# A three-block expert-layer kernel whose blocks close without GpSimd's drain instruction

## The chip, the cores and the metric

One core of one Trainium2 chip runs the whole program. The metric is the device time of one execution in microseconds (us). Three runs of the kernel before gave 1415.16, 1413.69 and 1415.35 us; their median is 1415.16 us. Engine names are those of the profile: PE is TensorE (PEld its weight loads), DVE is VectorE, ACT is ScalarE, POOL is GpSimd, SP is SyncE. A name with a q behind it (POOLq, SPq) is the sequencer of that engine, which runs waits, branches, register work and barriers.

## The reference, cut to what matters

```python
# first layer: a graph layer over a dense 10000 x 10000 adjacency
h = item_feat @ W_item.T + b_item
x = x + relu(adj @ h + layernorm(x) @ W_user.T + b_user)
# second layer: 8 experts, top 1, capacity C = 1563 rows each
t = layernorm(x); probs = softmax(t @ gate_w + gate_b)
idx = argmax(probs); prb = probs[idx]
pos = running count of the tokens before it that chose the same expert
kept = pos < C
buf[idx, pos] = t                       # rows past C are dropped
y = (relu(buf @ w1 + b1) @ w2 + b2)[idx, pos] * prb * kept
x = x + nan_to_num(y, nan=0, posinf=1e4, neginf=-1e4)
```

The inputs are 10000 tokens of width 128, and 8 experts with a hidden width of 512.

## The kernel before, in words

The program is three blocks, one behind the other. Each is opened by a plain `nc.Block()` (L185 in `stream`, L784 in `experts`, L1080 in `guard`), in which every engine has its own straight list of instructions. A block closes when the Python context that holds it is left, so the profile puts the closing instructions on the lines that call the three functions: L1141 for `stream`, L1143 for `experts`, L1145 for `guard`.
**Block one, `stream` (L1141).** The adjacency is streamed in 20 tiles of 500 users. Each number is split into a high and a low part on ACT (L259) and DVE (L377), and PE multiplies three products (L594 to L596). Behind each tile DVE finds each token's expert and its slot, and GpSimd scatters the tile's rows to the buffer `slots` in HBM by four indirect DMAs (`scatter`, L678): 80 in all. After its last scatter GpSimd waits until all 80 have landed (L688 and L689). SP, after the last tile, issues eight DMAs that fill the unused tails of the experts' regions (`fill_tails`, L237); each address is loaded from a tile first (L236).

**Block two, `experts` (L1143).** For each of 8 experts SP loads 14 blocks of 112 rows from `slots`, PE multiplies them with the two weight matrices, and DVE forms the result rows (L924). GpSimd writes the rows to `out` by indirect DMAs, one for each block of 112 rows (`write`, L1038): 112 in all. Rows without a token carry an index past the end and are skipped. At the end GpSimd waits until all 112 have landed; that is the loop

```python
for i in range(NATS):
    pool.wait_ge(written[i], len(range(i, E, NATS)) * (16 * BLOCKS))
```

at L1050 and L1051. DVE and PE meanwhile count results that are not finite, and leave a flag in `not_finite`.

**Block three, `guard` (L1145).** Every engine but ACT loads the flag (L1074) and branches past the repair loop if it is zero (L1075). GpSimd adds one to a semaphore first (L1118). With these inputs the repair loop is not entered, so the block is a load, a branch and the closing barrier, which is the program's end.

The semaphore increment that tells of a landed write is attached to the indirect DMA; the drain is not what tells any engine that a row has been written.

Of the kernel before, what the change touches and what calls it, by code (L numbers as in the profile page):

```python
# [57 lines left out]
def build(nc, adj_main, adj_rest, x, item_t, const, weights, w1, w2, out):  # L58
# [13 lines left out]
    def wait_alone(engine, semaphore, value):  # L72

        if type(value) is not int:
            engine.compute_val(value)
        engine.wait_ge(consts_in, 32)  # L77
        engine.wait_ge(semaphore, value)  # L78

    def stream(ctx, cst, wgt):  # L80
# [101 lines left out]
            v, b = divmod(order(u, c) - ring, FULL)  # L182
            return v * CHUNKS + b + 1

        block = ctx.enter_context(nc.Block())  # L185

        @block.sync
        def _(sp):
# [502 lines left out]
    def experts(ctx, cst, wgt):  # L691
# [89 lines left out]
            else:  # L781
                behind(e, q, g, DOWN_LAG + 1, do)

        block = ctx.enter_context(nc.Block())  # L784

        @block.sync
        def _(sp):
# [265 lines left out]
    def guard(ctx, cst):  # L1053

        def sb(name, shape, dt=f32):
            return ctx.enter_context(nc.sbuf_tensor(name, shape, dt))

        yb = sb("yb", [P, ROWS])
        row = sb("row", [ROWS, W])  # L1060
        y = sb("y", [ROWS, D])
        above = sb("above", [ROWS, D])
        below = sb("below", [ROWS, D])
        less = sb("less", [ROWS, D])
        finite = sb("finite", [ROWS, D], i32)
        fixed = sb("fixed", [ROWS, D])
        ps = ctx.enter_context(nc.psum_tensor("ps", [ROWS, D], f32))
        loaded, turned, guarding, rewritten, block_free = [
            ctx.enter_context(nc.semaphore(n)) for n in ("loaded", "turned", "guarding", "rewritten", "block_free")]
        STEPS = 5  # L1070

        def every(engine, body):

            flag = engine.value_load(not_finite[0:1, 0:1])  # L1074
            with engine.If(flag > 0):  # L1075
                with engine.Fori(0, E) as e:
                    with engine.Fori(0, BLOCKS) as b:
                        body(e, b, e * BLOCKS + (b + 1))

        block = ctx.enter_context(nc.Block())  # L1080

        @block.sync
        def _(sp):
            def body(e, b, k):
                sp.wait_ge(block_free, k)
                sp.dma_start(yb[:], y_all[e, :, bass.ds(b * ROWS, ROWS)]).then_inc(loaded, 16)
                page = sp.value_load(page_i[0:1, e, bass.ds(b, 1)], min_val=0, max_val=EMPTY)
                sp.dma_start(row[:], slots[bass.ds(page, ROWS), :]).then_inc(loaded, 16)
            every(sp, body)

        @block.tensor
        def _(pe):
            def body(e, b, k):
                pe.wait_ge(loaded, k * 32)
                nc.tensor.transpose(ps[:], yb[:], cst[:, IDENT:IDENT + P]).then_inc(turned, 1)
            every(pe, body)

        @block.vector
        def _(dve):
            def body(e, b, k):  # L1100
                def step(i, instruction):
                    instruction.then_inc(guarding, 1)
                    wait_alone(dve, guarding, k * STEPS + (i - STEPS))

                wait_alone(dve, turned, k)
                step(1, nc.vector.tensor_scalar(y[:], ps[:], row[:, PROB:PROB + 1], None, ALU.mult))
                nc.vector.tensor_scalar(above[:], y[:], 0.0, 1e4, ALU.is_gt, ALU.mult)
                nc.vector.tensor_scalar(below[:], y[:], 0.0, 1e4, ALU.is_lt, ALU.mult)
                step(2, nc.vector.tensor_tensor(less[:], y[:], y[:], ALU.subtract))
                nc.vector.tensor_scalar(finite[:], less[:], 0.0, None, ALU.is_equal)  # L1110
                step(3, nc.vector.tensor_tensor(fixed[:], above[:], below[:], ALU.subtract))
                step(4, nc.vector.copy_predicated(fixed[:], finite[:], y[:]))
                step(5, nc.vector.tensor_tensor(fixed[:], fixed[:], row[:, 0:D], ALU.add))
            every(dve, body)

        @block.gpsimd
        def _(pool):
            pool.sem_inc(block_free, 1)  # L1118

            def body(e, b, k):  # L1120
                wait_alone(pool, guarding, k * STEPS)
                nc.gpsimd.indirect_dma_start(out, bass.IndirectOffsetOnAxis(ap=row[:].bitcast(i32)[:, TOKEN:TOKEN + 1], axis=0),
                                             fixed[:], None, bounds_check=T - 1, oob_is_err=False).then_inc(rewritten, 16)
                wait_alone(pool, rewritten, k * 16)
                pool.sem_inc(block_free, 1)
            every(pool, body)

    with ExitStack() as ctx:
        not_finite = ctx.enter_context(nc.sbuf_tensor("not_finite", [1, 1], i32))
        consts_in = ctx.enter_context(nc.semaphore("consts_in"))  # L1130
        w1r_0 = ctx.enter_context(nc.sbuf_tensor("w1r0", [P, F], f32))
        w2r_0 = ctx.enter_context(nc.sbuf_tensor("w2r0", [P, FC, D], f32))
        w_first = ctx.enter_context(nc.semaphore("w_first"))
        pay = [ctx.enter_context(nc.sbuf_tensor(f"pay{i}", [TP, TJ, W], f32)) for i in range(2)]
        x1_stored = [ctx.enter_context(nc.semaphore(f"x1_stored{i}")) for i in range(2)]
        page_i = ctx.enter_context(nc.sbuf_tensor("page_i", [1, E, BLOCKS], i32))
        pages_ready = ctx.enter_context(nc.semaphore("pages_ready"))
        tails_set = ctx.enter_context(nc.semaphore("tails_set"))
        cst = ctx.enter_context(nc.sbuf_tensor("cst", [P, CONST_W], f32))
        wgt = ctx.enter_context(nc.sbuf_tensor("wgt", [P, WEIGHT_W], f32))  # L1140
        with ExitStack() as inner:  # L1141
            stream(inner, cst, wgt)
        with ExitStack() as inner:  # L1143
            experts(inner, cst, wgt)
        with ExitStack() as inner:  # L1145
            guard(inner, cst)
# [51 lines left out]
```

## Time and profile before

| | |
|---|---|
| median of three runs | 1415.16 us |
| lowest, highest of them | 1413.69, 1415.35 us |
| the profiled execution's own time | 1414.9 us |
| its span, first to last instruction | 1413.1 us |
| so around the span | 1.8 us |

The profile's span begins with the first instruction of the program and ends with the last. Times of day in the rows below count from its start. A row of an instruction on a source line gives its count, the shortest, median and longest duration in ns, and the start of the first and of the last in us.

### The profile page before, as it was taken

Reading aid. Unit: us, or ns where it says so; the run is one execution under the profiler, and the core shown is the slowest. Engines: PE = TensorE matmul, PEld = TensorE weight load, DVE = VectorE, ACT = ScalarE, POOL = GpSimd, SP = SyncE. Lnnn points to the kernel's source line nnn. Section 1 sums busy time; section 2 is a strip of 40 time slices with the busy share of each in tenths; the row PEclk is TensorE's granted clock in tenths of the full one; section 3 lists DMA queues with packets and bytes.
Section 4 is the critical chain, followed back from the end, with each engine's and each line's share of the span. In section 5 each row is a group of like instructions: output and inputs, shape, how many; then the busy total and the mean of one; then the engine's idle time right before and its main releaser. Section 6 shows DMA issues by size and latency. Waiting matters only on the chain. (4 is left out here: it accounts for less than half of the span.)

```text
span 1413.1 us, 19307 instructions
## 1 busy us (share of the span) xinstructions
PE 1343.4 (95%) x6308; PEld 1103.4 (78%) x6308; DVE 1204.1 (85%) x2126; ACT 1016.1 (72%) x1241; POOL 246.8 (17%) x198
## 2 busy tenths in 40 slices
PE   7999999999999999999999999999999993599993
PEld 5778888888888888888888888888888883588882
DVE  5779999999999999999999999999999994356652
ACT  4667777787887777778877877788777772466661
POOL 0000101101101011011010110110101102066764
PEclk9999999999999999999999999999999996699997
DMA  8999999999999999999999999999999993666530
GB/s 287 289 318 389 368 368 386 366 374 386 359 392 364 369 386 362 371 391 360 384 369 356 381 371 365 386 361 381 372 369 373 361 366 85 172 164 192 146 107 26
DMA packets 174944, 458.16 MB, mean 324 GB/s; under 512 B 26789, under 2 KB 68057, under 8 KB 174844
## 3 DMA queue, kind: packets, MB, share of 16 engines
q1 hardware_dynamic: 161020, 445.06, 87.0%
q0 software_dynamic: 13824, 11.88, 2.9%
q8 instruction: 50, 0.82, 0.2%
q14 instruction: 50, 0.41, 0.1%
HBM read 429.28 MB, written 32.45 MB: 327 GB/s over the span
## 5 line engine op out<-in xcount | busy, mean ns | idle before, releaser
L377 DVE TENSOR_TENSOR a_lo<-raw,a_hi 128x1000 fp32r<-128x1000 f32 x780 | 899.8, 1194 | 48.9 <-ACT a_hi L259 42.1
L259 ACT ACTIVATE a_hi<-raw 128x1000 fp32r<-128x1000 f32 x780 | 795.5, 1037 | 174.1 <-PE acc L596 170.6
L594 PE MATMUL acc<-a_hi,h_hi 128*128 128x500 f32 x1560 | 624.8, 401 | 0.4 <-DVE a_lo L377 0.2
L595 PE MATMUL acc<-a_lo,h_hi 128*128 128x500 f32 x1560 | 607.8, 390 | 0.0
L596 PE MATMUL acc<-a_hi,h_lo 128*128 128x500 f32 x1560 | 606.6, 389 | 0.0
L594 PEld LDWEIGHTS acc<-a_hi,h_hi 128*128 128x128 f32 x1560 | 293.9, 188 | 61.3 <-issue 4.7
L596 PEld LDWEIGHTS acc<-a_hi,h_lo 128*128 128x128 f32 x1560 | 293.8, 188 | 59.7
L595 PEld LDWEIGHTS acc<-a_lo,h_hi 128*128 128x128 f32 x1560 | 293.8, 188 | 59.1 <-issue 4.4
L678 POOL DMA_INDIRECT slots<-pay,slot_i x80 | 130.6, 1632 | 966.5 <-DVE slot_i L501 892.7
L1038 POOL DMA_INDIRECT out<-nat x112 | 115.0, 1027 | 89.1 <-DVE nat L924 63.5
L851 ACT ACTIVATE hr<-ps,wgt 128x336 f32<-128x336 f32 (+1 forms) x128 | 68.8, 589 | 11.6 <-PE ps L984 10.5
L900 DVE TENSOR_TENSOR xl<-ps_x,xh 128x448 fp32r<-128x448 f32 (+1 forms) x32 | 18.1, 566 | 68.4 <-ACT xh L843 68.4
L860 ACT ACTIVATE yt<-ps_y,wgt 128x448 f32<-128x448 f32 (+1 forms) x32 | 18.8, 588 | 55.1 <-issue 31.8
L982 PE MATMUL ps<-xh,w1h 128*128 128x336 f32 (+1 forms) x128 | 47.4, 371 | 0.0
L1002 PE MATMUL ps_y<-hr,w2r 128*128 128x336 f32 (+1 forms) x128 | 47.3, 492 | 0.0
L924 DVE SCALAR_TENSOR_TENSOR nat<-ps_o,nat 112x128 f32<-112x128 f32 x112 | 31.7, 344 | 16.4 <-PE ps_o L1011 16.4
L984 PE MATMUL ps<-xh,w1l 128*128 128x336 f32 (+1 forms) x128 | 44.6, 348 | 0.0
L983 PE MATMUL ps<-xl,w1h 128*128 128x336 f32 (+1 forms) x128 | 44.5, 347 | 0.0
L967 PE MATMUL ps_x<-cst,nat 112*128 112x112 f32 x112 | 17.1, 271 | 28.1 <-DMA nat<-slots 28.1
L291 ACT ACTIVATE xn2t<-ps_x 128x500 f32<-128x500 f32 x20 | 11.8, 591 | 41.6 <-PE ps_x L626 41.6
L252 ACT ACTIVATE h_hi<-ps_h 128x256 fp32r<-128x256 f32 (+1 forms) x40 | 15.3, 382 | 34.7 <-PE ps_h L578 34.5
L967 PEld LDWEIGHTS ps_x<-cst,nat 112*128 112x128 f32 x112 | 14.2, 148 | 30.2 <-DMA nat<-slots 28.6
(115 smaller groups left out, 899.2 us busy)
## 6 DMA issues: line engine op xcount, KB each, us to landing
raw<-adj_main SPq DMA_DIRECT2D x780, 500.0 KB, 5.8
nat<-slots SPq DMA_DIRECT2D x16, 451.5 KB, 4.7
nat<-slots SPq DMA_DIRECT2D x16, 338.6 KB, 5.6
early<-item_t SPq DMA_DIRECT2D x39, 128.0 KB, 3.1
xin<-x_in SPq DMA_DIRECT2D x20, 224.0 KB
out<-pay SPq DMA_DIRECT2D x20, 224.0 KB
slots<-early SPq DMA_DIRECT2D x9, 451.5 KB, 5.3
y_all<-yt SPq DMA_DIRECT2D x16, 224.0 KB
```

The lines of the kernel that those rows point to most:

```text
L259: nc.scalar.activation(a_hi[n % SPLIT][:], raw[n % RAW][:], ACT.Copy).then_inc(hi_ready, 1)
L377: nc.vector.tensor_tensor(a_lo[n % SPLIT][:], raw[n % RAW][:], a_hi[n % SPLIT][:].bitcast(f32), ALU.subtract).then_inc(lo_ready, 1)
L594: nc.tensor.matmul(acc[par][:], wh, hi, start=(t == 0), stop=False)
L595: nc.tensor.matmul(acc[par][:], wh, lo, start=False, stop=False)
L596: last = nc.tensor.matmul(acc[par][:], wl, hi, start=False, stop=False)
L678: nc.gpsimd.indirect_dma_start(slots, bass.IndirectOffsetOnAxis(ap=slot_i[v % 2][:, j:j + 1], axis=0), pay[v % 2][:, j, :], None, bounds_c ...
L851: nc.scalar.activation(hr[(e * G + g) % 3][:, f, 0:n], ps_1[f][:, 0:n], ACT.Relu, bias=b1_of(e, f)).then_inc(relu_done, 1)
L982: nc.tensor.matmul(o, wh, xh[q][:, c0:c0 + n], start=True, stop=False)
L983: nc.tensor.matmul(o, wh, xl[q][:, c0:c0 + n], start=False, stop=False)
L984: nc.tensor.matmul(o, wl, xh[q][:, c0:c0 + n], start=False, stop=True).then_inc(up_made, 1)
L1002: last = nc.tensor.matmul(o, w2r[e % 3][:, f, :], hr[(e * G + g) % 3][:, f, 0:n], start=(f == 0), stop=(f == FC - 1))
L1038: nc.gpsimd.indirect_dma_start(out, bass.IndirectOffsetOnAxis(ap=token, axis=0), row[:, 0:D], None, bounds_check=T - 1, oob_is_err=False). ...
```

## The change

All three blocks are opened with `no_gpsimd_drain=True`. The closing barrier of each stays, and GpSimd takes part in it as before, but without the DRAIN ahead of it. The waits of GpSimd on `scattered` (L688, L689) and on `written` (L1050, L1051) are not touched. Nothing else differs.

```diff
@@ stream @@
-        block = ctx.enter_context(nc.Block())
+        block = ctx.enter_context(nc.Block(no_gpsimd_drain=True))
@@ experts @@
-        block = ctx.enter_context(nc.Block())
+        block = ctx.enter_context(nc.Block(no_gpsimd_drain=True))
@@ guard @@
-        block = ctx.enter_context(nc.Block())
+        block = ctx.enter_context(nc.Block(no_gpsimd_drain=True))
```

## Rows read from the trace of the kernel before

**Rows 1.** The page's head and busy times of the engines, whole span.

```profile
span 1413.1 us, 19307 instructions
...
PE 1343.4 (95%) x6308; PEld 1103.4 (78%) x6308; DVE 1204.1 (85%) x2126; ACT 1016.1 (72%) x1241; POOL 246.8 (17%) x198
```

**Rows 2.** The chain that ended last, in time order: start us, us, what; its end.

```profile
1399.86 0.94 POOL out L1038
```

**Rows 3.** Busy us of the engines by stretch, end of the span.

```profile
core 0: us, PE busy (x) PEld busy (x) DVE busy (x) ACT busy (x) POOL busy (x), PEclk, DMA share, GB/s
...
1400.00:1401.00 1.00, 0.00 (x0) 0.00 (x0) 0.00 (x0) 0.00 (x0) 0.81 (x1) 0.50 0.02 1
...
1405.00:1408.00 3.00, 0.00 (x0) 0.00 (x0) 0.00 (x0) 0.00 (x0) 0.00 (x0) 0.50 0.00 0
1408.00:1411.00 3.00, 0.00 (x0) 0.00 (x0) 0.00 (x0) 0.00 (x0) 0.00 (x0) 0.50 0.00 0
```

**Rows 4.** Instructions on L1051, GpSimd's waits for the written rows.

```profile
L1051 POOLq EVENT_SEMAPHORE  x2: 17/30/43, 1395.6 to 1402.0; - x2
```

**Rows 5.** Instructions on L1143, the closing of block two.

```profile
L1143 POOLq EVENT_SEMAPHORE  x2: 17/17/17, 1411.4 to 1411.5; - x2
...
L1143 PEldq DRAIN  x1: 240/240/240, 1394.2 to 1394.2; - x1
...
L1143 DVEq DRAIN  x1: 179/179/179, 1394.4 to 1394.4; - x1
L1143 POOLq COMPARE_BRANCH  x1: 38/38/38, 1402.0 to 1402.0; - x1
L1143 POOLq DRAIN  x1: 9199/9199/9199, 1402.2 to 1402.2; - x1
```

**Rows 6.** Waits of SP's sequencer: who, for whom, us in total, times, longest.

```profile
SPq L1143 <- PEq L1143: 17.4, 1, 17.4
...
SPq L1141 <- PEq L1141: 0.2, 1, 0.2
```

**Rows 7.** DMA traffic of all queues from 1402 to 1413 us.

```profile
DMA packets 0, 0.00 MB, mean 0 GB/s; under 512 B 0, under 2 KB 0, under 8 KB 0
```

**Rows 8.** Instructions on L1141, the closing of block one.

```profile
L1141 POOLq EVENT_SEMAPHORE  x2: 17/17/17, 1203.3 to 1203.4; - x2
...
L1141 POOLq DRAIN  x1: 716/716/716, 1201.2 to 1201.2; - x1
...
L1141 SPq DRAIN  x1: 7/7/7, 1203.3 to 1203.3; - x1
```

**Rows 9.** Instructions on L1145, the closing of block three.

```profile
L1145 POOLq EVENT_SEMAPHORE  x2: 17/17/17, 1412.9 to 1413.0; - x2
...
L1145 POOLq DRAIN  x1: 46/46/46, 1412.4 to 1412.4; - x1
...
L1145 DVEq DRAIN  x1: 63/63/63, 1412.8 to 1412.8; - x1
```

**Rows 10.** GpSimd's indirect DMAs on L678 and L1038, all of them.

```profile
L678 POOL DMA_INDIRECT slots<-pay,slot_i x80: 1187/1627/2055, 155.2 to 1195.6; - x80
...
L1038 POOL DMA_INDIRECT out<-nat x112: 939/945/1526, 1238.0 to 1399.9; - x112
```

**Rows 11.** The same on L1038, the first 13 and the last 13.

```profile
L1038 POOL DMA_INDIRECT out<-nat x13: 941/958/1526, 1238.0 to 1255.4; - x13
...
L1038 POOL DMA_INDIRECT out<-nat x13: 941/945/1088, 1384.7 to 1399.9; - x13
```

**Rows 12.** Instructions on L1193, ahead of block one.

```profile
L1193 POOLq INC_SWDGE_SEM  x1: 31/31/31, 0.1 to 0.1; - x1
```

**Rows 13.** GpSimd's waits for DVE from 1290 to 1401 us: total, times, longest.

```profile
POOL out L1038 <- DVE nat L924: 15.1, 19, 1.5
```

## The prediction

> **What bounds the kernel now.** I read the page's head first. PE is busy 95% of the span and GpSimd (POOL) 17% [rows 1]. From that alone a change on GpSimd would be worth nothing, since an engine that is idle five sixths of the time hides its own overhead. But a share is a mean over stages, and this change sits at three points only, the closings of the blocks. So the next view is the end of the chain that ended last. It closes with an indirect write of GpSimd that starts at 1399.86 us and takes 0.94 us [rows 2], that is, until 1400.8 us. The span ends at 1413.1 us [rows 1]. The reader should stumble here: 12.3 us at the end belong to no busy engine. The table by stretch confirms it: one instruction in 1400 to 1401, and from 1405 to 1411 all five engines at 0.00 [rows 3].
>
> Register, wait and drain instructions do not count as busy, so the view to open is the list of instructions on the source lines of the closings. GpSimd's wait for the written rows passes at 1402.0 us [rows 4]. Its branch to the closing starts at 1402.0, its DRAIN starts at 1402.2 us and takes 9199 ns, and the barrier's first GpSimd instruction follows at 1411.4 us [rows 5]. The other engines are long there: DVE's drain starts last, at 1394.4 us, and takes 179 ns, so it ends at 1394.6 us [rows 5]. SP, which waits in the barrier, shows a wait of 17.4 us in one piece [rows 6]. That view names PE's sequencer as what it waited for; since PE's drain lasted from 1394.2 us for 240 ns [rows 5], PE had long been done, and it was GpSimd. For 9.2 us, then, the whole chip waits for one instruction.
>
> **What the drain is doing in that time.** It is not waiting for the rows: the semaphore wait ahead of it had passed [rows 4], and from 1402 to 1413 us no packet of any queue moves, which excludes data, late landings and instruction loading alike [rows 7]. It is some work or wait inside GpSimd that the profile does not name. Spread over the 112 writes of the block [rows 10] it is 9199 / 112 = 82 ns each. I take this as a size only; the drain of block one doesn't follow it, since 80 scatters stand ahead of it [rows 10] and it takes 716 ns [rows 8], 9 ns each.
>
> The Trainium skill, page "PSUM — Partial Sum Buffer", section "Engine vs sequencer instructions", says that a drain waits for the engine to go fully idle. By that rule alone a drain behind finished writes would be about as short as block three's 46 ns, and the change would be worth nothing (1415.2 us); the 9199 ns after the last visible work disagree, and the row decides the sum.
>
> **The change part by part.** Three instructions go; nothing is added or moved, and no DMA is issued differently.
>
> Block one. GpSimd's drain starts at 1201.2 us and ends at 1201.9 us. SP, still issuing the fills of the tails, reaches its own drain at 1203.3 us, and GpSimd's barrier instruction starts at 1203.3 us too [rows 8]. SP waits 0.2 us there [rows 6], so SP ends this closing. Without the drain GpSimd waits 0.7 us longer for SP. Worth: 0.0. Cover: 1203.3 - 1201.9 = 1.4 us of SP's issuing; were that gone, the drain would have been worth its 0.7 us at most.
>
> Block two. The barrier can open when the last of the five is there. Without the drain GpSimd stands at its barrier instruction where the drain now starts, 1402.2 us instead of 1411.4 us: 9.2 us. What is late next is GpSimd itself, through its wait for the written rows, 7.6 us behind DVE (1402.2 - 1394.6), so nothing else takes the place of the drain. The whole 9.2 us lies on the path.
>
> Block three. GpSimd's drain takes 46 ns from 1412.4 us; DVE's starts at 1412.8 us and takes 63 ns, and GpSimd's barrier instruction stands at 1412.9 us [rows 9]. DVE is last; GpSimd's drain is hidden by 0.4 us. Worth: 0.0. That holds if what GpSimd does there (a semaphore increment, a register load, a branch) doesn't have to wait for the work that the drain did. These are sequencer instructions, and no GpSimd engine instruction follows the last write; so I take no delay.
>
> Sum: 0.0 + 9.2 + 0.0. The profiled execution's own time is 1414.9 us, its span 1413.1 us; 1414.9 - 9.2 = 1405.7 us, with a span of 1403.9 us. The median of the runs, 1415.16 us, lies 0.3 us above the profiled execution; against it the sum is 1406.0 us. I forecast 1405.9 us, 0.65% faster.
>
> The one cost that the trace cannot show is what becomes of the drain's work when nobody drains. From below it is nothing (never done in the timed part). From above it is 82 ns for each of all 192 writes, 15.7 us. I take nothing: after the last write there is no GpSimd engine instruction left inside the span to pay it, and within a block the writes do not get dearer as undrained ones pile up. The first 13 writes of block two have a median of 958 ns, the last 13, with some hundred undrained ones ahead of them, 945 ns [rows 11].
>
> **The rivals.**
>
> *It moves behind the program (0.11).* If the work must be done by the time the run counts as finished, the 9.2 us leave the span but not the time. The profile shows 1.8 us around the span now, so something does run there. Against it: those 1.8 us hold no sign of such a walk. Time: 1415.2 us, up to 0.7 us more if block one's work comes along. The Trainium skill, page "VectorE: DVE Perf Modes", section "The DRAIN you can't avoid", says that the runtime puts short drains of its own on all five engines around a kernel. By that rule one of them could inherit the wait; no row here shows it.
>
> *It grows and is paid elsewhere (0.06): slower.* If the work is charged per write since the last drain, and some other instruction has to do it (INC_SWDGE_SEM at the program's start, 31 ns now [rows 12], or one behind the end), it covers 192 writes instead of 112, since block one's drain no longer clears the first 80. At 82 ns each that is 15.7 us in place of 9.2, so 1415.2 + 6.5 = 1421.7 us. It decides from the point where the price per write passes 9.2 / 192 = 48 ns. Against it: block one's 80 cost 9 ns each, not 82.
>
> *The queue of undrained writes fills up in block two (0.05).* Up to 112 writes without a drain are shown to work at full speed [rows 10, 11]; 192 are not shown. If the first 80 then have to be cleared while block two writes, at 82 ns each, 6.6 us come onto GpSimd. From 1290 us on it waits 15.1 us for DVE, in 19 pieces of at most 1.5 us [rows 13]; an early stall disappears there (1405.9 us), a late one leaves 9.2 - 6.6 = 2.6 us of gain, 1412.6 us.
>
> **How the numbers follow.** My forecast gets 0.78: the place, the length and the lateness of everything else come from rows, and only the fate of the drain's work is open. 0.2% of the time, 2.8 us, is about what a measurement of this kernel can tell from no change. Faster by more than that: the forecast and half of the third rival, 0.80. Within it: the first rival and the other half, 0.14 rounded. Slower: the second, 0.06. The forecast's own range is 1404.2 to 1407.6 us, 1405.9 with the 1.7 us by which the three runs differ (1413.69 to 1415.35) to both sides; it holds some 0.75. To leave out no more than 2 in 10 the range must reach through the third rival to the first, 1415.4 us; the second stays outside.
>
> **What would show it.** In the changed profile: no DRAIN of GpSimd on the three closings; on block two's, the barrier's first GpSimd instruction at about 1402.2 us; SP's wait there 17.4 - 9.2 = 8.2 us; a span of about 1403.9 us, with 1.8 us around it still. Block one's closing should stand at 1203.3 us as now, and block three should last 1.5 us from barrier to barrier (1411.5 [rows 5] to 1413.0 [rows 9]). The forecast is wrong if the span shrinks and the time around it grows by the same (first rival), if GpSimd's first instruction or the time around the span takes over 10 us (second), or if writes of L1038 show lengths far above 1526 ns (third), or if some other GpSimd instruction ahead of the barrier takes the 9.2 us.

## The result, and the profile after

The changed kernel takes 1407.07 us in the median of six runs (1405.72 to 1408.13), the kernel before 1414.76 us in six runs (1413.69 to 1416.61). The ratio is 0.9942 with a 95% interval of 0.9932 to 0.9952. On 1414.76 us that is a gain of 8.2 us, with an interval of 6.8 to 9.6 us; the two medians themselves lie 7.7 us apart. The forecast was 9.2 us, to 1405.9 us. The profiled execution of the changed kernel took 1406.22 us with a span of 1404.4 us, so the time around the span is 1.8 us, as before.

The head of the page of the changed kernel, which answers to [rows 1]:

```profile
span 1404.4 us, 19316 instructions
...
PE 1342.2 (96%) x6308; PEld 1102.2 (78%) x6308; DVE 1204.0 (86%) x2126; ACT 1016.6 (72%) x1241; POOL 246.8 (18%) x198
```

The busy times are those of before to within 1.2 us; the engines do the same work. There are nine instructions more. Where they come from stands in the list of instructions on the closing of block two, L1143, which answers to [rows 5]:

```profile
L1143 ACTq EVENT_SEMAPHORE  x2: 17/17/17, 1392.7 to 1402.8; - x2
L1143 SPq EVENT_SEMAPHORE  x2: 17/17/17, 1394.7 to 1402.8; - x2
L1143 PEldq EVENT_SEMAPHORE  x2: 51/51/51, 1395.0 to 1402.8; - x2
L1143 DVEq EVENT_SEMAPHORE  x2: 21/21/21, 1395.1 to 1402.8; - x2
L1143 POOLq EVENT_SEMAPHORE  x2: 17/17/17, 1402.7 to 1402.8; - x2
...
L1143 DVEq DRAIN  x1: 179/179/179, 1394.9 to 1394.9; - x1
L1143 POOLq COMPARE_BRANCH  x1: 33/33/33, 1402.5 to 1402.5; - x1
```

GpSimd has no DRAIN here; its barrier instruction follows its branch within 0.2 us, at 1402.7 us instead of 1411.4 us [rows 5].
SP's waits in the barriers, which answer to [rows 6]:

```profile
SPq L1143 <- PEq L1143: 8.1, 1, 8.1
...
SPq L1145 <- PEq L1145: 1.0, 1, 1.0
...
SPq L1141 <- PEq L1141: 0.2, 1, 0.2
```

SP waits 8.1 us at the end of block two where it waited 17.4 us; 8.2 us had been forecast. At block one's end it waits 0.2 us in both.

The span shrank by 8.7 us and not by 9.2 us in these two executions because GpSimd came to the end of its writes later. This is its wait for them, on L1051 (compare [rows 4]):

```profile
L1051 POOLq EVENT_SEMAPHORE  x2: 17/30/43, 1395.9 to 1402.4; - x2
```

1402.4 us against 1402.0 us is within the variation from one execution to the next: in the five kernels below that only leave out drains, or add a fill behind the last write, the same row lies between 1400.7 and 1402.6 us.

Block one's closing and block three's, as far as they answer to [rows 8, 9]:

```profile
L1141 POOLq EVENT_SEMAPHORE  x2: 17/17/17, 1203.2 to 1203.3; - x2
...
L1141 SPq DRAIN  x1: 7/7/7, 1203.1 to 1203.1; - x1
```

```profile
L1145 POOLq EVENT_SEMAPHORE  x2: 17/17/17, 1404.2 to 1404.3; - x2
...
L1145 DVEq DRAIN  x1: 73/73/73, 1404.1 to 1404.1; - x1
```

Block one ends with SP, as before. Block three lasts from 1402.8 to 1404.3 us from barrier to barrier, 1.5 us as before. And the rows that would have shown a rival, the instruction at the program's start [rows 12] and the writes of block two [rows 10]:

```profile
L1193 POOLq INC_SWDGE_SEM  x1: 31/31/31, 0.1 to 0.1; - x1
```

```profile
L1038 POOL DMA_INDIRECT out<-nat x112: 936/942/1523, 1238.8 to 1400.3; - x112
```

Both are unchanged: the writes took 939/945/1526 ns before [rows 10].

### The profile page after: what moved, and what is told of

It reads as the page before. It is cut to its first block and busy times, and to the rows that moved or that the text cites. A ratio compares the mean times of both kernels' runs of the same rounds, so it can differ in the third digit from the quotient of the medians.

```text
span 1404.4 us, 19316 instructions
## 1 busy us (share of the span) xinstructions
PE 1342.2 (96%) x6308; PEld 1102.2 (78%) x6308; DVE 1204.0 (86%) x2126; ACT 1016.6 (72%) x1241; POOL 246.8 (18%) x198
## 5 line engine op out<-in xcount | busy, mean ns | idle before, releaser
L678 POOL DMA_INDIRECT slots<-pay,slot_i x80 | 130.6, 1632 | 966.5 <-DVE slot_i L501 892.6
L1038 POOL DMA_INDIRECT out<-nat x112 | 114.9, 1026 | 90.1 <-issue 70.5
```

Of the source, the lines that this page charges most:

```text
L678: nc.gpsimd.indirect_dma_start(slots, bass.IndirectOffsetOnAxis(ap=slot_i[v % 2][:, j:j + 1], axis=0), pay[v % 2][:, j, :], None, bounds_c ...
```

## The experiments

That the time fell does not yet say what the drain did with its 9.2 us, nor which of the three removals mattered. Three theories were set against each other. A: a drain does work that is owed for each write, and if one drain is left out, the next one pays. B: something goes on by itself for a fixed time behind the last write, and a drain only waits for it to end. C: the wait belongs to the place at the end of block two.

**Only block two without the drain.**

```diff
 experts:
-        block = ctx.enter_context(nc.Block())
+        block = ctx.enter_context(nc.Block(no_gpsimd_drain=True))
```

> Only block two closes without GpSimd's drain; blocks one and three keep theirs. Block three's drain then stands 1.4 us behind the place of the one removed. Theory A (the drain does work that is owed for each write, and the next drain pays it): block three's drain takes about 9.2 us, the time stays at that of the kernel before (ratio 0.999 to 1.001). Theory B (something goes on by itself for a fixed time behind the last write, and the drain only waits for its end): block three's drain takes 9.2 - 1.4 = 7.8 us, ratio about 0.999. Theory C (the wait belongs to the place, at the end of block two): block three's drain stays at 46 ns, ratio about 0.994 as with all three removed.

Measured: ratio 0.9997 (0.9987 to 1.0006). The wait for the written rows, the list on block three's closing, L1145, and SP's waits:

```profile
L1051 POOLq EVENT_SEMAPHORE  x2: 17/30/43, 1396.3 to 1402.6; - x2
```

```profile
L1145 POOLq DRAIN  x1: 9194/9194/9194, 1403.8 to 1403.8; - x1
L1145 DVEq DRAIN  x1: 63/63/63, 1404.2 to 1404.2; - x1
```

```profile
SPq L1145 <- PEq L1145: 9.6, 1, 9.6
SPq L1143 <- PEq L1143: 8.1, 1, 8.1
```

The removed drain's whole time is back one block later: 46 ns became 9194 ns, and SP waits in block three's barrier instead. It began 1.2 us behind the wait for the written rows (1402.6 to 1403.8 us), where the removed one began 0.2 us behind it (1402.0 to 1402.2 us, [rows 4, 5]). That is 1.0 us later, and it wasn't shorter for it, so nothing had gone on by itself. Theory A stands; B and C fall.

**Blocks one and two without it, and block one alone.** The same edit in two blocks, and in `stream` alone.

> Blocks one and two close without GpSimd's drain, block three keeps it. Theory A: block three's drain pays for 192 writes, 9.9 us if block one's part is 0.7 us (ratio about 1.000), 15.7 us if it is 82 ns for each (ratio 1.004). Theory B: 7.8 us, ratio 0.999. Theory C: 46 ns, ratio 0.994.

> Only block one closes without GpSimd's drain. Block two's drain then has 192 writes ahead of it instead of 112. At 82 ns for each write it would take 15.7 us and the time would grow by 6.5 us (ratio 1.0046). If block one's 0.7 us is simply added, it takes 9.9 us (ratio 1.0005). If what counts is block two's writes alone, or a time, it stays at 9.2 us (ratio 1.000).

Measured: 1.0000 (0.9991 to 1.0010) and 1.0001 (0.9991 to 1.0010). The drain that is left, first of the kernel without those of blocks one and two, then of the one without block one's:

```profile
L1145 POOLq DRAIN  x1: 9544/9544/9544, 1402.9 to 1402.9; - x1
```

```profile
L1143 POOLq DRAIN  x1: 9544/9544/9544, 1400.9 to 1400.9; - x1
```

With 192 writes ahead of it, a drain takes 0.35 us more than with 112. That is neither 82 ns for each of the 80 scatters (6.6 us) nor the 0.7 us of block one's drain.

**Blocks two and three without it.** The edit in `experts` and `guard`; block one's drain stays.

> Blocks two and three close without GpSimd's drain, block one keeps it. If the gain of the change is the drain behind the last write and whatever drain would come after it, and block one's is hidden, the ratio is 0.994 (0.993 to 0.995) as with all three removed. If leaving out block one's drain has a part in the gain or costs something, the ratio differs from that by more than 0.001.

Measured: 0.9932 (0.9918 to 0.9946), 1406.16 us. Block one's drain is there and takes 724 ns, hidden behind SP:

```profile
L1141 POOLq DRAIN  x1: 724/724/724, 1201.8 to 1201.8; - x1
...
L1141 SPq DRAIN  x1: 7/7/7, 1203.5 to 1203.5; - x1
```

So the gain needs the pair to go: the drain of block two and the one of block three, together. Block one's removal has no part in it that these runs can tell.

**An instruction of GpSimd's engine in place of the drains.** From the changed kernel, with a fill in block three:

```diff
             pool.sem_inc(block_free, 1)
+            nc.gpsimd.memset(idle[:], 0.0).then_inc(idle_set, 1)
+            pool.wait_ge(idle_set, 1)
```

> All three drains removed, and in block three GpSimd fills a tile of 128 x 8 and waits for it before it closes. If only a drain does the work that the writes leave, the fill takes about 0.1 us and the ratio stays at 0.994. If any instruction that runs on GpSimd's engine behind the writes has to wait for that work or do it, block three is longer by about 9 us and the ratio is 1.000.

Measured: 0.9935 (0.9920 to 0.9950). The fill:

```profile
L1121 POOL MEMSET idle<- x1: 105/105/105, 1402.9 to 1402.9; 128x8 f32 x1
```

It starts 0.6 us behind the wait for the written rows (1402.3 us here) and takes 105 ns. GpSimd's engine took a fill at once; of all that was tried behind the writes, only a drain pays. The Trainium skill, page "PSUM — Partial Sum Buffer", section "Engine vs sequencer instructions", says that a drain waits for the engine to go fully idle. The fill and the 9199 ns of the drain disagree with that as the whole account, and the measurement decides: what the drain is charged for doesn't keep the engine from other work.

**The price of one write.** The kernel before with five more drains, each behind a wait for GpSimd's own last writes; in block one after the tiles 4 and 14:

```diff
                                                  oob_is_err=False).then_inc(scattered[v % 2], 16)
+                if v in (4, 14):
+                    pool.wait_ge(scattered[v % 2], (v // 2 + 1) * 16 * TJ)
+                    pool.drain()
...
+                if g == G - 1 and e in (0, 2, 5):
+                    pool.wait_ge(written[e % NATS], (e // NATS + 1) * (16 * BLOCKS))
+                    pool.drain()
```

> The kernel before with five more drains of GpSimd, each behind a wait for the last writes of its own: in block one behind 20 and 60 of the 80 scatters, in block two behind 14, 42 and 84 of the 112 writes (so 14, 28, 42 and 28 since the drain ahead). What is read are the lengths of the drains, not the time, which may grow by their sum. Theory A (82 ns for each write of block two since the last drain): 1.1, 2.3, 3.4 and 2.3 us in block two, and 0.2, 0.35 and 0.2 us (9 ns each) in block one. Theory B or C: the drains in the middle are short, some 0.1 to 0.7 us, and the one at the end of block two keeps its 9.2 us.

Each length of a drain from here on comes from one execution. Where the same drain stands in several of these kernels its lengths agree closely: 9194 to 9199 ns behind block two's 112 writes, 716 to 724 ns behind block one's 80 scatters.

The drains of block two, with 14, 28, 42 and 28 writes since the one ahead (the line numbers are those of this kernel):

```profile
L1045 POOLq DRAIN  x1: 1193/1193/1193, 1263.7 to 1263.7; - x1
L1045 POOLq DRAIN  x1: 2324/2324/2324, 1307.4 to 1307.4; - x1
L1045 POOLq DRAIN  x1: 3467/3467/3467, 1366.9 to 1366.9; - x1
L1149 POOLq DRAIN  x1: 2324/2324/2324, 1407.7 to 1407.7; - x1
```

From 14 to 28 it is 1131 ns more, from 28 to 42 another 1143 ns: 81 ns a write. With 112 writes at 9199 ns, (9199 - 1193) / 98 = 81.7 ns. With none, block three's drain before took 46 ns [rows 9]; 46 + 14 x 81.7 = 1190 ns. So in block two a drain costs 46 ns and 82 ns for each write since the drain ahead, and theory A's figures for block two (1.1, 2.3, 3.4, 2.3 us) came out. The drains of block one, behind 20, 40 and 20 scatters, did not:

```profile
L683 POOLq DRAIN  x1: 1693/1693/1693, 396.5 to 396.5; - x1
L683 POOLq DRAIN  x1: 374/374/374, 960.1 to 960.1; - x1
...
L1147 POOLq DRAIN  x1: 1674/1674/1674, 1202.3 to 1202.3; - x1
```

20 scatters cost as much as 20 writes, though they carry 125 rows of 1032 bytes and not 112 of 512: the price is for a DMA, not for rows or bytes. But 40 cost as much as 4 (46 + 4 x 81.7 = 373 ns), and 80 as much as 8 (716 ns, against 700). So 36 and 72 of them had been cleared without a drain; "cleared" here and below means that the next drain no longer charges for them, which is all that the rows show of it.

**When that happens.** Two more drains in block one, behind 32, 36 and 12 scatters (the edit as above, with `v in (7, 16)`):

> The kernel before with two more drains in block one, behind 32 and 68 of the 80 scatters (so 32, 36 and 12 since the drain ahead). By 60 ns + 82 ns for each write not yet cleared: 2.7 us behind 32 and 1.0 us behind 12 by every theory so far. Behind 36: 3.0 us if the clearing that left 8 of 80 and 4 of 40 comes with the 37th scatter, about 60 ns if it comes with the 36th. If the clearing follows time instead of count, the 32 or the 36 are cleared in part.

```profile
L683 POOLq DRAIN  x1: 2673/2673/2673, 562.7 to 562.7; - x1
L683 POOLq DRAIN  x1: 2987/2987/2987, 1070.0 to 1070.0; - x1
...
L1144 POOLq DRAIN  x1: 1021/1021/1021, 1199.3 to 1199.3; - x1
```

46 ns and 81.7 ns for each give 2660, 2987 and 1026 ns: all of 32, 36 and 12 are paid for by these drains. Nothing is cleared up to 36, although the 36 took 507 us (562.7 to 1070.0); 36 of 40 are cleared. To tell count from time, every scatter was issued twice, and a drain put behind the sixth tile:

```diff
+    spare = nc.dram_tensor("spare", (EMPTY + TAIL, W), f32, kind="Internal").ap()
...
                 for j in range(TJ):
-                    nc.gpsimd.indirect_dma_start(slots, ...
+                    for to in (slots, spare):
+                        nc.gpsimd.indirect_dma_start(to, ...
+                if v == 5:
+                    pool.wait_ge(scattered[v % 2], (v // 2 + 1) * 32 * TJ)
+                    pool.drain()
```

> The kernel before with every scatter issued twice, the second to a spare buffer, and a drain behind the sixth tile (so 48 and 112 scatters since the drain ahead, in the time of 24 and 56). If all landed scatters are cleared each time 36 have gathered: 12 and 4 are left, 1.0 and 0.4 us. If the clearing goes by time, about 508 us for the 36 of the kernel before: 48 are left, 4.0 us, and 32 to 40, 2.7 to 3.3 us. The time grows by the scatters at the end of block one and is not read.

```profile
L685 POOLq DRAIN  x1: 1367/1367/1367, 458.2 to 458.2; - x1
L1146 POOLq DRAIN  x1: 1357/1357/1357, 1207.9 to 1207.9; - x1
```

1.4 us is 16 left, of 48 and of 112 (46 + 16 x 81.7 = 1353 ns); neither expectation gave that figure. It fits a clearing that comes at some point from the 37th to the 40th DMA since the last one and takes in the tiles ahead of the one being scattered. With eight to a tile the 33rd to the 40th are one tile, the 32 before it are cleared, and 48 - 32 = 112 - 96 = 16. With four to a tile it is the 36 before the 37th. That everything landed is cleared does not fit as well: GpSimd begins the 37th and the 40th scatter at 444.99 and 450.93 us, and from the tile's start at 437 us to 444.99 us the queue of its DMAs had moved 264 packets, to 450.93 us 578, where one scatter is 128 (10240 for the 80 of the kernel before).

```profile
444.99 1.92 POOL L680 DMA_INDIRECT slots<-pay,slot_i  x1 [0.30 <-issue]
450.93 1.20 POOL L680 DMA_INDIRECT spare<-pay,slot_i  x1 [0.30 <-issue]
```

```profile
q0 software_dynamic: 264, 0.26, 10.1%
q0 software_dynamic: 578, 0.58, 12.9%
```

So about two to four scatters of the tile had gone through and were not cleared; each would have made the drain 82 ns shorter. How GpSimd tells what may be cleared is not shown. Time alone is ruled out: 48 were not all left. The next kernel makes the second DMA narrow, rows of 8 numbers instead of 258 (`spare` is 8 wide):

> As the kernel with every scatter issued twice, but the second one writes rows of 8 numbers instead of 258, the same 125 rows, and so 48 and 112 DMAs ahead of the two drains again. If somewhere from the 37th to the 40th DMA all that have landed are cleared, whatever their size, 16 are left each time, 1.4 us. If it goes by room, and a narrow one takes a third of a wide one, 48 take the room of 32 wide ones and none is cleared: 4.0 us; the second drain then finds 8, 16 or 56. The time is not read.

```profile
L685 POOLq DRAIN  x1: 1375/1375/1375, 457.6 to 457.6; - x1
L1146 POOLq DRAIN  x1: 1362/1362/1362, 1207.8 to 1207.8; - x1
```

Again 16 and 16: the width of a row has no part in it. One scatter of the kernel with two full ones took 6455 ns, the 13th of its 160, long before the 37th; with narrow rows none took over 2053 ns, so it isn't what a clearing costs.

**The same in block two.** Block two's 112 writes are all paid, so the limit of block one does not hold there. Each write issued twice, the second to a spare buffer:

```diff
-                    nc.gpsimd.indirect_dma_start(out, ...
+                    for to in (out, spare):
+                        nc.gpsimd.indirect_dma_start(to, ...
```

> The kernel before with each of the 112 writes of block two issued twice, the second to a spare buffer, so 224 ahead of block two's drain. If nothing is cleared in block two but by the drain: 60 ns + 224 x 82 ns = 18.4 us. If a clearing as in block one comes at some count above 112, the drain is shorter by 82 ns for each write cleared; a limit of 128, say, leaves about 96 to 100, 8 us. If the limit of 37 to 40 held here too, 224 would leave under 40, 3 us at most; that the kernel before pays for all 112 speaks against it. The time grows, since GpSimd has twice as many writes to issue, and is not read.

```profile
L1040 POOL DMA_INDIRECT out<-nat x112: 937/942/1523, 1239.2 to 1525.4; - x112
L1040 POOL DMA_INDIRECT spare<-nat x112: 937/942/1521, 1240.4 to 1526.6; - x112
```

```profile
L1145 POOLq DRAIN  x1: 9199/9199/9199, 1529.0 to 1529.0; - x1
```

224 writes cost what 112 cost: 112 were cleared on the way, and the writes themselves are no longer for it. So there is a limit here too, somewhere from the 113th to the 224th; the kernel before stays below it.

**What block one hands on.** Block one without its drain, and drains in block two behind 14, 42 and all 112 writes:

> Block one closes without GpSimd's drain, and two more drains stand in block two, behind 14 and 42 of its 112 writes (14, 28 and 70 since the drain ahead, and the scatters that block one has left ahead of the first). With 8 scatters left and 82 ns for each DMA: 22 of them, 1.86 us, then 2.35 us and 5.8 us. If half of the 8 are cleared on the way into block two, as the 0.35 us of the kernel without block one's drain suggests: 18, 1.53 us. If they are cleared all: 14, 1.2 us, and the 0.35 us came from something later in block two. The time is not read.

```profile
L1042 POOLq DRAIN  x1: 1867/1867/1867, 1261.8 to 1261.8; - x1
L1042 POOLq DRAIN  x1: 2334/2334/2334, 1306.0 to 1306.0; - x1
```

```profile
L1146 POOLq DRAIN  x1: 5754/5754/5754, 1402.1 to 1402.1; - x1
```

1867 ns is 22 (46 + 22 x 81.7 = 1843): the 8 that block one leaves are paid with the first 14 of block two. The other two are 28 and 70. In the two kernels that reach block two's or block three's drain with these 8 and the 112 writes ahead of it, 120, 9544 ns is 116 (46 + 116 x 81.7 = 9523), 4 fewer than that. What cleared those 4, and by what rule the limit is under 40 for the scatters and over 112 for the writes, is not settled by these runs.

## Why the prediction was right, point by point

**The place and the length.** Right. The barrier opened where GpSimd's branch ends, and no other engine took the place of the drain: DVE's drain began at 1394.9 us, GpSimd's barrier instruction at 1402.7 us. What is late next is GpSimd's wait for its writes, as forecast.

**Block one, worth 0.0.** Right, by the kernel without blocks two's and three's drains (0.9932) beside that without all three (0.9942), whose intervals overlap, and by the kernel without block one's alone (1.0001). Times with intervals of 1.4 us and more to either side could not tell 0.7 us; the rows do. In the changed kernel GpSimd's branch stands at 1200.7 us and its barrier instruction at 1203.2 us, behind SP's drain at 1203.1 us. What the forecast left out is that block one's drain also takes a debt away: left out alone, it makes block two's drain 0.35 us longer (9544 against 9199 ns), which the times cannot tell either.

**Block three, worth 0.0.** Right for the sum, but a step with a hole. It read the 46 ns as the price of that drain, and they were its price only because block two's drain stood ahead of it. With block two's gone the same instruction costs 9194 ns. Term by term the sum would have predicted a gain of 9.2 us for block two alone; the run shows 0.0003 of the time, no more than noise. All three went at once, and so the hole did not show. The right unit is the pair.

**The drain's work.** The figure of 82 ns a write, taken "as a size only", is the price (81.7 ns). The objection to it, 9 ns each in block one, was a wrong division: 72 of the 80 had been cleared, and the 8 left cost the same. When nobody drains, no row and no time of the run shows a cost in its place: the taken value, nothing, held.

**The rivals.** Moved behind the program: no; the time around the span is 1.8 us before and after. Grown to 192 writes and paid elsewhere: no; even a drain with 192 ahead takes 9.5 us and not 15.7, and INC_SWDGE_SEM stays at 31 ns. The ground that the forecast gave against it, 9 ns each in block one, was the wrong division above, so its small chance was right by luck in that part. Filled up in block two: a limit exists, but writes past it, in the kernel with 224, take 937/942/1523 ns, and so cost nothing that shows; in the changed kernel they take 936/942/1523 ns.

**"Nothing is added."** Wrong, without weight: 12 barrier instructions of 17 to 51 ns are added. Block three still takes 1.5 us.

**The size.** 9.2 us lies inside 6.8 to 9.6 us. The median is 1.2 us above the forecast, inside its own range of 1404.2 to 1407.6 us. The kernel without the drains of blocks two and three came to 1406.16 us and the one with the fill to 1406.05 us, beside 1415.38 us of the kernel before on their chip: 9.2 and 9.3 us. That speaks for the size of the term. Where the missing 1 us of the first comparison went is not shown; with intervals this wide it may be no more than the difference between runs.

## What to carry to other kernels

Where the span's end has no busy engine, open the list of sequencer instructions on the closing lines: one of them can hold the whole program for microseconds. Here the GpSimd drain behind indirect DMAs that semaphores had already told of was pure cost (82 ns for each DMA not yet cleared, 9.2 us), and it is hidden only where another engine is later. In a kernel like this, take out every drain behind the last such DMA or none, since the next one pays for the one left out; a row that shows an instruction as cheap may show only who paid ahead of it.

## What the runs showed of the hardware that was not expected

The drain's price goes by the number of indirect DMAs not yet cleared, not by rows or bytes: about 82 ns each for writes of 112 rows of 512 bytes and scatters of 125 rows of 1032, and the same 16 left in a mix with rows of 32 bytes. A part of them is cleared without a drain, and without a longer DMA row that could be its cost: 36 of 40 and 72 of 80 scatters, 32 of 48 where they came eight in a burst, 112 of 224 writes. And a drain that starts 1.0 us later behind its writes is not shorter (9194 against 9199 ns), so what it does is not done ahead of it.
